# Mixture 0's expert products behind the first attention, the tail's weight work between layer 1's attentions, and filler products in short stages

## The edit

- `experts0` as a stage is gone. Experts 0 to 2 are loaded during the first attention, 3 to 7 from the start of layer 0's finish, and the products are made there, 0 and 1 ahead of its transposes, the others behind its projections.
- The tail's ten loads are issued in the first stage (`prepare`) rather than in layer 0's projection.
- In the first attention ScalarE issues the small transfers of the row maxima, SyncE did before.
- `tail_weights` as a stage is gone; its operations stand in the stage between layer 1's two attentions.
- The recurrence's bias products stand in `l2_ssm`, and the sixteen fillers ahead of its first step are gone.
- Fillers are added at a dozen places.

```diff
+def keep_warm(pe, core, bank, n):
+    for _ in range(n):
+        pe.matmul(core.ps[:, bank, :], core.ident_bf[:], core.busy[:], start=True, stop=True)
 # prepare, SyncE
                 core.early.load_first(sp, d)
+                tail.load(sp, d)
                 sp.wait_ge(loaded, 48)
 # l0_project
-                if tail is not None:
-                    tail.load(sp, d)
...
+                keep_warm(pe, core, 1, 10)
                 for t in range(TILES):
                     pe.wait_ge(ve_done, t + 5)
 # attention
+        def to_rows(eng, u):
+            eng.dma_start(QS.every(maxima_at[0], maxima_at[1], PARTS * SETS)[:, UNIT * u:UNIT * (u + 1), :], mparts[:]).then_inc(maxima_in, 16)
...
                 for m in range(outs, GROUPS):
+                    keep_clock(2)
                     turn_out(m, turns)
+                keep_clock(4)
...
                     a.activation(mparts[:], core.ps[0:PARTS * MXR, 7, 0:P], ACT.Copy).then_inc(mx_kept, 1)
+                    if maxima_by_scalar:
+                        a.wait_ge(mx_kept, u + 1)
+                        to_rows(a, u)
 # l0_finish
+                def _(sp):
+                    experts.load(sp, core.dram, 1)
...
                 pe.wait_ge(early.l0_out_in, 32)
+                    pe.wait_ge(experts.loaded[0], 32)
+                    experts.multiply(pe, core, (0, 1))
...
                 project(TILES - 1)
+                    experts.multiply(pe, core, (2,))
+                    pe.wait_ge(experts.loaded[1], 32)
+                    experts.multiply(pe, core, range(3, MOE0_E))
+                keep_warm(pe, core, 0, 5)
...
+                    for g in range(2):
+                        experts.keep(a, core, g)
 # mixture, TensorE
                 pe.wait_ge(loaded, loads)
+                keep_warm(pe, core, 1, 2)
...
+                keep_warm(pe, core, 7, 10)
 # Experts0: parts = experts 0 to 2, 3 to 7
+    def multiply(self, pe, core, experts):
+        for e in experts:
+            part = 0 if e in self.parts[0] else 1
+            w_in, w_out = self.halves[part]
+            at = e - self.parts[part].start
+            for c in range(4):
+                m = pe.matmul(core.ps[:, 6 + e // 4, (e % 4) * D:(e % 4 + 1) * D], w_in[:, at, c, :], w_out[:, at, c, :], start=(c == 0), stop=(c == 3))
+            if e % 4 == 3:
+                m.then_inc(self.made, 1)
+    def keep(self, a, core, g):
+        a.wait_ge(self.made, g + 1)
+        a.activation(self.M[:, g * BANK:(g + 1) * BANK], core.ps[:, 6 + g, :], ACT.Copy).then_inc(self.kept, 1)
 # l1_between, TensorE (work holds what tail_weights did, the same operations)
                 pe.wait_ge(early.l1_w2_in, 32)
+                    work.low_first(pe)
                 for q in range(QT):
                     m = pe.transpose(core.ps[:, 0, q * P:(q + 1) * P], O[:, q, :], core.ident[:])
                 m.then_inc(turned, 1)
+                    work.low_second(pe)
+                keep_warm(pe, core, 6, 2)
                 pe.wait_ge(kept, 1)
                 pe.matmul(core.ps[:, 2, :], w[:, 0, :], cT[:], start=True, stop=True).then_inc(made, 1)
+                keep_warm(pe, core, 6, 2)
                 pe.wait_ge(outed, 1)
                 pe.matmul(core.ps[:, 4, :], w[:, 1, :], OT[:], start=True, stop=True).then_inc(q_made, 1)
-                for _ in range(8):
+                    work.turn(pe)
+                for _ in range(4):
 # l1_between, ScalarE, GpSimd, VectorE
+                    work.keep_low(a)
...
                 queries.scalar_middle(a, bq[:])
+                    work.keep_turned(a)
...
+                    work.scale_all(g)
...
+                    work.ternarize(v)
                 queries.less_high(v, core.ps[:, 4, :], unit[:, 0:1])
                 queries.less_middle(v, bq[:])
+                    work.add_low(v)
 # l1_finish
+                    keep_warm(pe, core, 6, 5)
                     pe.wait_ge(mixed, b + 1)
...
+                keep_warm(pe, core, 6, 12)
 # l2_ssm; ones and zeros are set by GpSimd, VectorE set them before
+                pe.wait_ge(constants, 2)
+                bias = early.rnn_b
+                pe.matmul(core.ps[:, 0, :], bias[:, 0, :], ones[0:1, :], start=True, stop=False, skip_group_check=True)
+                pe.matmul(core.ps[0:RNN_H, 1, :], bias[:, 1, 0:RNN_H], ones[0:1, :], start=True, stop=False, skip_group_check=True)
+                keep_warm(pe, core, 3, 14)
                 project(BATCH - 1)
+                keep_warm(pe, core, 3, 4)
 # scan_and_tail
-                pe.wait_ge(ones_set, 2)
-                pe.matmul(ff, wx[:, 0, :], cat[:], start=True, stop=False, skip_group_check=True)
-                pe.matmul(ff, bias[:, 0, :], ones[:], start=False, stop=False, skip_group_check=True)
-                pe.matmul(gates, wx[:, 1, 0:RNN_H], cat[:], start=True, stop=False, skip_group_check=True)
-                pe.matmul(gates, bias[:, 1, 0:RNN_H], ones[:], start=False, stop=False, skip_group_check=True)
-                keep_clock(16)
+                pe.matmul(gates, wx[:, 1, 0:RNN_H], cat[:], start=False, stop=False, skip_group_check=True)
+                pe.matmul(ff, wx[:, 0, :], cat[:], start=False, stop=False, skip_group_check=True)
                 for k in range(SEQ):
```

More of the change, by code:

```diff
@@ L282, in rstd_tokens, with prepare @@
         rstd_group(g, core, pool_done, ve_done, mv, rstd, n)
-def prepare(core):
+def prepare(core, tail):
     d = core.dram
@@ L308, in _, with l0_project @@
                 v.tensor_copy(core.mask_k[:], masks[:, 1, :]).then_inc(made, 1)
-def l0_project(core, buf, tail):
+def l0_project(core, buf):
     d = core.dram
@@ L519, with attention @@
 LEAD = 4
-def attention(core, name, plan, QS, KS, maxima_at, V, O, early_sync=None, early_scalar=None, keepers=1):
+def attention(core, name, plan, QS, KS, maxima_at, V, O, early_sync=None, early_scalar=None, keepers=1, maxima_by_scalar=False):
     DH = plan.dh
@@ L563, in _ @@
                     early_sync(sp)
-                for u in range(UNITS):
-                    sp.wait_ge(mx_kept, u + 1)
-                    sp.dma_start(QS.every(maxima_at[0], maxima_at[1], PARTS * SETS)[:, UNIT * u:UNIT * (u + 1), :], mparts[:]).then_inc(maxima_in, 16)
+                if not maxima_by_scalar:
+                    for u in range(UNITS):
+                        sp.wait_ge(mx_kept, u + 1)
+                        to_rows(sp, u)
             @block.tensor
@@ L803, in _, with l0_finish @@
                     norm(m)
-def l0_finish(core, buf):
+def l0_finish(core, buf, experts):
     d = core.dram
@@ L826, in l0_finish @@
         ve_done2, pool_done2 = s.sem("ve_done2"), s.sem("pool_done2")
+        if experts is not None:
+            experts.halves.append(experts.tiles(s, 1))
         with s.block() as block:
+            if experts is not None:
+                @block.sync
+                def _(sp):
+                    experts.load(sp, core.dram, 1)
             @block.tensor
@@ L830, in _ @@
                 pe.wait_ge(early.l0_out_in, 32)
+                if experts is not None:
+                    pe.wait_ge(experts.loaded[0], 32)
+                    experts.multiply(pe, core, (0, 1))
                 def project(t):
                     pe.wait_ge(copied, t + 1)
-                    if t >= 4:
-                        pe.wait_ge(taken, t - 3)
+                    if t >= 2:
+                        pe.wait_ge(taken, t - 1)
                     for c in range(2):
-                        m = pe.matmul(core.ps[:, 4 + t % 4, 0:D], gT[:, t % 4, c, :], wo[:, c, :], start=(c == 0), stop=(c == 1))
+                        m = pe.matmul(core.ps[:, 4 + t % 2, 0:D], gT[:, t % 4, c, :], wo[:, c, :], start=(c == 0), stop=(c == 1))
                     m.then_inc(made, 1)
@@ L887, in _ @@
                     v.wait_ge(made, t + 1)
-                    v.tensor_copy(y[:, t, :], core.ps[:, 4 + t % 4, 0:D]).then_inc(taken, 1)
+                    v.tensor_copy(y[:, t, :], core.ps[:, 4 + t % 2, 0:D]).then_inc(taken, 1)
                     if t % GROUP == GROUP - 1:
@@ L1114, in _ @@
                 norm_apply(v, pool_done, own, Y, core.X, mv, rstd, 3)
[L1117 to L1146, removed]
@@ new lines, with __init__, tiles, load @@
+class Experts0:
+    def __init__(self, s, M):
+        self.M = M
+        self.parts = (range(0, 3), range(3, MOE0_E))
+        self.halves = [self.tiles(s, 0)]
+        self.loaded = [s.sem("ex_loaded0"), s.sem("ex_loaded1")]
+        self.made, self.kept = s.sem("ex_made"), s.sem("ex_kept")
+    def tiles(self, s, half):
+        return [s.sb(f"ex{half}_{name}", [P, len(self.parts[half]), 4, D]) for name in ("w_in", "w_out")]
+    def load(self, sp, d, half):
+        es = slice(self.parts[half].start, self.parts[half].stop)
+        w_in, w_out = self.halves[half]
+        sp.dma_start(w_in[:].rearrange("p e c i -> p (e c) i"), d["L0_ffn_w_in"][es].rearrange("e (c p) i -> p (e c) i", p=P)).then_inc(self.loaded[half], 16)
```

(40 more changed lines are left out.)

191 lines of the change are left out of this document (99 added, 92 removed).

## The program it belongs to

```python
x = _layernorm(x + _L0_attn_ref(x, ...))   # attention with a gate
x = _layernorm(x + _L0_ffn_ref(x, ...))    # mixture 0: top 2 of 8 experts, w_in then w_out, nothing between
x = _layernorm(x + _L1_attn_ref(x, ...))   # attention, then a second attention over past states
x = _layernorm(x + _L1_ffn_ref(x, ...))    # mixture 1
x = _layernorm(x + _L2_attn_ref(x, ...))   # a linear scan, then a recurrent cell over 512 steps:
    # ff1 = tanh(cat @ ff1_w.T + ff1_b); ff2 likewise
    # t_i = sigmoid((cat @ ta_w.T + ta_b) * 0.1 + (cat @ tb_w.T + tb_b))
    # h   = ff1 * (1 - t_i) + t_i * ff2
x = _layernorm(x + _L2_ffn_ref(x, ...))    # ternary weights: scale = mean|w|, w = clip(round(w/scale), -1, 1) * scale
x = _layernorm(x + _L3_attn_ref(x, ...))   # four state-space layers
x = _layernorm(x + _L3_ffn_ref(x, ...))    # mixture 3, its routing over all batches
```

## Baseline

| | |
|---|---|
| time, median of 3 | 1243.81 us (1242.5 to 1248.22) |
| the profiled execution: time | 1249.27 us |
| its span (slowest core; all cores 1235.0 to 1247.5 us) | 1247.5 us |
| mean granted TensorE clock, cores | 0.919 to 0.929 |
| PE, DVE, ACT, POOL busy | 86%, 42%, 43%, 19% of the span |
| recurrence's first step | 439.3 us |
| granted clock, 140 to 180 us; 400 to 440 us | 0.61 and 0.64; 0.50 and 0.53 |
| DMA rate in the first three fortieths (31 us each) | 175, 182, 119 GB/s |

### Its profile

The page is one execution under the profiler, slowest core; times in us unless marked ns, Lnnn a source line. Parts: engine busy times, 40 slices in busy tenths (PEclk is TensorE's granted clock), DMA queues, the critical chain, the costliest instruction groups (busy, mean ns, idle before and its releaser), DMA issues. The chain is left out here.

```text
span 1247.5 us, 18584 instructions; the slowest of 8 cores (1235.0 to 1247.5 us)
## 1 busy us (share of the span) xinstructions
PE 1071.1 (86%) x6312; PEld 600.4 (48%) x6312; DVE 528.8 (42%) x1741; ACT 541.9 (43%) x2253; POOL 231.8 (19%) x705
## 2 busy tenths in 40 slices
PE   2669447988958599999999999999999999998865
PEld 2234322322314155555566666666666666655534
DVE  0645475826727411111434443444344344434453
ACT  0325121752733134444555554555555555533321
POOL 0312252201213100000112121222121122214240
PEclk9779767988977599999999999999999999998986
DMA  7750003011000100000000000000000000000000
GB/s 175 182 119 2 1 0 91 2 36 35 3 1 0 51 1 2 1 1 1 2 1 2 1 1 1 1 1 1 2 1 2 1 2 1 2 1 1 1 0 8
DMA packets 24239, 22.87 MB, mean 18 GB/s; under 512 B 4741, under 2 KB 20984, under 8 KB 23688
## 3 DMA queue, kind: packets, MB, share of 16 engines
q1 hardware_dynamic: 24040, 21.56, 7.0%
q10 hardware_dynamic: 96, 0.05, 0.0%
HBM read 16.50 MB, written 1.70 MB: 15 GB/s over the span
## 5 line engine op out<-in xcount | busy, mean ns | idle before, releaser
L1814 PE MATMUL ps<-rnn_busy,ident_bf 128*128 128x512 bf16 x1470 | 411.2, 382 | 0.0
L2016 ACT ACTIVATE rnn_act<-ps 64x1 f32<-64x1 f32 x1024 | 167.5, 164 | 301.2 <-PE ps L1923 284.7
L2235 DVE SCALAR_TENSOR_TENSOR rnn_history<-rnn_act,tail_sign 128x1 f32<-128x1 f32 x512 | 112.4, 220 | 434.9 <-ACT rnn_act L2018 434.9
L1924 PE MATMUL ps<-rnn_history,early_rnn_wh 128*128 128x1 f32 x1024 | 195.8, 260 | 0.0
L1923 PEld LDWEIGHTS ps<-rnn_history,early_rnn_wh 128*64 128x64 f32 x1024 | 97.8, 134 | 202.5 <-DVE rnn_history L2235 175.2
L1814 PEld LDWEIGHTS ps<-rnn_busy,ident_bf 128*128 128x128 bf16 x1470 | 154.7, 120 | 67.5 <-issue 6.8
L1924 PEld LDWEIGHTS ps<-rnn_history,early_rnn_wh 128*128 128x128 f32 x1024 | 152.2, 188 | 7.6
L1923 PE MATMUL ps<-rnn_history,early_rnn_wh 128*64 128x1 f32 x1024 | 141.4, 207 | 0.9 <-DVE rnn_history L2235 0.9
L2018 ACT ACTIVATE rnn_act<-ps 128x1 f32<-128x1 f32 x512 | 87.7, 171 | 12.6
L583 PE MATMUL ps<-l_KS,l_QS 128*128 128x512 bf16 (+1 forms) x192 | 70.5, 373 | 10.4 <-DMA l_QS<-l0a_mparts 6.2
L2119 DVE SCALAR_TENSOR_TENSOR rnn_cv<-rnn_taps,tail_cols,rnn_cv 128x128 f32<-128x128 f32 x192 | 55.5, 343 | 1.2 <-ACT rnn_cv L1945 1.1
(11 more groups left out here) (502 smaller groups left out, 1438.2 us busy)
## 6 DMA issues: line engine op xcount, KB each, us to landing
ex_w_in<-in_L_ffn_w_in SPq DMA_DIRECT2D x4, 512.0 KB, 8.2
ex_w_out<-in_moe_w_outT SPq DMA_DIRECT2D x4, 512.0 KB, 8.5
tail_w_in<-in_L_attn_W_in SPq DMA_DIRECT2D x1, 1552.0 KB, 10.5
l_QS<-l_parts SPq DMA_DIRECT2D x6, 256.0 KB, 5.5
l_KS<-l_parts SPq DMA_DIRECT2D x6, 256.0 KB, 6.6
w_routed<-in_moe_wT SPq DMA_DIRECT2D x1, 1024.0 KB, 6.8
early_moe_up<-in_moe_gate_upT SPq DMA_DIRECT2D x1, 1024.0 KB, 5.2
l_QS<-scratch_qk SPq DMA_DIRECT2D x3, 256.0 KB, 4.6
```

The lines of the kernel that those rows point to most:

```text
L1814: pe.matmul(idle_ps, core.ident_bf[:], busy[:], start=True, stop=True)
L1924: pe.matmul(ff[:, k:k + 1], wh[:, 0, :], history[:, k:k + 1], start=False, stop=True, skip_group_check=True).then_inc(summed, 1)
L2016: a.activation(act[hf * RNN_H:(hf + 1) * RNN_H, k % 2, 1:2], gates[:, k:k + 1], ACT.Tanh).then_inc(bent_s, 1)
L2235: v.scalar_tensor_tensor(out=history[:, k + 1:k + 2], in0=act[:, k % 2, 1:2], scalar=w.sign[:], in1=act[:, k % 2, 0:1], op0=ALU.add, op1=A ...
```

## Expected

Outside the long recurrence, a chain of short barrier-ended stages, mostly at reduced TensorE clock, was taken as the bound. Terms -16 - 4 + 5 - 2 - 12.9 + 3 - 9 - 4 gave about -40 us: 1204 us, range 1188 to 1219.

## On the chip

Change in run time: -2.5%.

The changed kernel takes 1214.37 us (median of 4 runs, 1213.93 to 1215.34). The kernel before took 1245.37 us in the runs taken beside it (median of 4, 1242.5 to 1248.22). The ratio is 0.9752, with a 95% interval of 0.9726 to 0.9778: the change makes the kernel 31.0 us faster. The time falls inside the predicted range, and ten us above the predicted value.

What follows compares the result with a forecast made beforehand.

Steps and rivals of the forecast that it cites:

- The expert stage returns 16 us: Start of kernel: removing the 26.8 us expert stage gains only 16, as the first barrier waits for SyncE's tail-load issue.
- The head maxima leave SyncE's queue: First attention: the head maxima no longer sit behind a weight load in SyncE's queue, minus 4 us.
- Five experts arrive late: End of layer 0's finish: weights land near 148 us and multiplying follows, plus 5; better clock in mixture 0, minus 2.
- The tail's stage goes: After mixture 0: the stage from 171.1 to 184.0 us disappears, minus 12.9; a remainder between the attentions costs plus 3.
- The recurrence opens with two products: Scan's start: two products remain of 14.3 us of products and fillers; the rest moves into the previous stage's wait, minus 9.
- The other fillers give 4 us: Fillers other than those at the recurrence's opening: they give 4 us at a better clock.
- The strongest way to end slower: Low clock, fillers delaying seven stages about 4 us each, first barrier held until 34 us: about 1252 us; slower chance 0.02.

## Afterwards

### Why the prediction was right in its direction, and too optimistic by nine us

The kernel became 31.0 us faster (1214.37 against 1245.37 us), where 40 had been forecast. The cause of the gain is that work left the chain of barrier-separated stages that leads to the recurrence's first step: this step begins 31.4 us earlier (407.88 instead of 439.30 us; 29.3 in the mean of the eight cores), and from there to the last of the 512 steps it takes 666.6 us as before. Three parts carry it. Read from the stages of the slowest cores, the expert products give 8.1 us (a stage of 26.9 gone, 5.6 returned in layer 0's finish, and 13.2 taken back by the first stage, into which the tail's loads were moved), the tail's weight work 11.5 (a stage of 13.0 gone, 1.5 returned between the attentions) and the recurrence's opening 10.8 (13.3 less, 2.5 returned in the linear scan). Two of them were undone alone: with the tail's stage put back the kernel took 9.2 us more, with the opening put back the first step came 7.8 us later. The experts' move was not undone by itself.

That the tail's loads, and not the expert products, take the 13.2 us is shown by one run: with only the tail's ten loads put back into layer 0's projection, the kernel took 1200.66 us, 13.7 less than the changed one. In the first stage the loads are issued until 19.5 us, because single issues hold SyncE for 4.44 and 5.56 us, and the barrier waits for SyncE.

Point by point:

- *The expert stage returns 16 us, as its 26.8 us are partly lost to the first barrier; the projection starts near 18 us.* The mechanism was right and the size short: it started at 20.4 us, which leaves 13.7 (34.1 to 20.4). The term that was mis-sized is the issue of the tail's ten loads, put at 10.5 us: it took 15.4 (4.1 to 19.5).
- *The head maxima leave SyncE's queue, where they sat behind a weight load: minus 4.* This step failed. On the slowest cores the wait for the first maxima grew from 6.19 to 7.86 us and the attention by 2.2 us; in the mean of the eight cores the wait stayed at 4.6 us and the attention grew by 1.0. The place in SyncE's queue had cost only 0.02 to 1.69 us; the rest was the transfer itself. The prediction saw the queue, but not that the change had put 1.5 MB of expert weights beside the 1 MB of routed weights, just ahead of the same small transfer. With all these loads held back until the maxima had landed, the wait was 1.89 us (0.46 to 1.89 on the eight cores), with the same queue for the maxima. The Trainium skill says in "DMA: Bandwidth & Descriptors", section "Issuing engines are not separate DMA queues", that transfers issued by different engines run on the same 16 DMA engines and interleave, and that another issuer saves only the time to issue. The trace agrees: 7.86 us on a queue of its own beside the weights, 1.89 without them, and a gain of at most 1.69 us from the issue.
- *Five experts arrive late at the end of layer 0's finish: plus 5; mixture 0 returns 2.* Near enough, but with some luck: plus 5.6 (a wait of 6.20 us for the weights, then 7.2 us of products, which end 5.8 us behind VectorE), and minus 1.6. The prediction's own terms, weights at 148 and five us of products against a stage's end at 150.2, make about 3 and not 5; the weights then came earlier than put (13.2 us after the stage's start, not 15) and the products took longer.
- *The tail's stage goes (minus 12.9), and 3 us return between the attentions.* Right, and a little better: minus 13.0 and plus 1.5. With the tail's stage put back, the stage between the attentions took 11.5 us, against 15.2 with the work in it: the work costs 3.7 there, more than forecast, but the stage had become shorter by 2.2 otherwise.
- *The recurrence opens with two products instead of four and 16 fillers, with some overshoot of the fillers: minus 9.* The mechanism held, the size was too small by 1.8 (with the opening alone put back, the two stages together took 8.8 us more, so 2.0 of the 10.8 have another source): minus 13.3 in the opening, where the two products took 1.04 and 1.12 us at full clock instead of about 2 each, and plus 2.5 in the linear scan, whose 14 fillers held its last product until 4.4 us after the scan's end.
- *The other fillers give 4 us at a better clock.* This step failed too: layer 1's finish gave 1.5 us, the two projections 0.7 and 0.6, an attention 0.4, but mixture 1 lost 1.0 and the second attention 0.5, which is 1.7 in all. With every added filler taken out but the 18 of the linear scan, the first step came 0.7 us later on the slowest core and 2.3 earlier in the mean of the eight, and the two shorter runs took 1211.83 and 1214.0 us against 1214.37: no gain of these fillers can be seen. The mean clock of the cores was 0.938 to 0.948 there, against 0.950 to 0.954: a higher granted clock was taken for time, and most of these stages do not give it.

What fell short makes 6.2 us for the maxima, 2.3 each for the first stage and the other fillers, and 1 for layer 0's finish and mixture 0; the tail and the opening gave 1.6 and 1.8 more than forecast. That leaves 8.4, the difference between the sum of 39.9 and the 31.4 us at the first step, to a rounding. So the time lies in the range partly by luck: misses in both directions were set against each other.

The strongest way to end slower was that the early loads hold the first barrier until 34 us and that the fillers delay seven stages at a low clock. The first half came true in part (20.4 us), the second did not. But the fillers have another effect that the prediction had no term for, as it took the recurrence as unchanged: without any added filler the kernel took 1285 to 1431 us. On seven of the eight cores of the profiled run the recurrence then begins at half clock and stays there for up to 165 us, with a step of 2.12 instead of 1.19 us. In the kernel before, four products and 16 fillers stood directly ahead of the first step, and the clock rose within the last of them (0.50 until 438 us, 1.00 from 440); the 18 in the linear scan replace them. With these alone, every core entered at full clock in the profiled run, and the kernel took 1211.83 us. Two longer runs of that kernel (1222.56 and 1224.87 us) leave open whether the other fillers help in some runs. That the forecast held is owed to these 18 fillers too, for which it gave another reason.

### What to carry to other kernels

Where stages end in a barrier of all engines, a load issued in a stage can cost that stage its issue, even if nobody there needs the data (13.7 us here): put loads where the issuing engine has slack, and look at the issue rows of the queue for single issues of several us. Before a small transfer on the critical path gets a queue of its own, look at what else the DMA engines move at that moment. Letting the large loads start after it took the first wait away here, but moved most of it to the next transfer. Fillers are to be judged by the time of the stage behind them, not by the clock: most of them paid nothing that can be seen here, but those just ahead of a long chain of small steps, which decided the clock at which it began, were worth 60 us and more.

### What the runs showed of the hardware that was not expected

- A low clock can persist although TensorE never pauses in the records. In the run without added fillers, core 4 was busy for 20.00 of each 20 us between 420 and 560 us, as the profile models it, with a granted clock of 0.50 (the lower level, 1.2 GHz), and reached full clock only after about 570 us; another core of the same run, with the same instructions, had it right after its first steps. The Trainium skill says in "TensorE: Matmul & The Clock Gate", section "What's actually happening", that the throttled state is the default and that activity releases it. The entry into the recurrence agrees (0.50 ahead of the 18 fillers, 1.00 behind them); core 4 of the run without fillers differs: its records are without a gap, and the clock stays at 0.50. Which difference between the cores decided it stays open.
- The issues of two small loads (48 and 64 KB) held SyncE for 4.44 and 5.56 us, while their neighbours took 0.43 to 1.12. It happened with earlier loads in flight. The second was as slow where the same loads stood in layer 0's projection (5.34 us in the kernel before, 4.91 with the loads put back); over the eight cores of these three runs it took 3.08 to 7.16 us.
- A transfer of a few KB on a queue in which nothing else stood made TensorE wait 7.86 us beside 2.5 MB of weights on another queue, and 1.89 us without them (3.51 to 7.86 and 0.46 to 1.89 us over the eight cores).
